# The spectral layer of a four-layer mixing kernel, worked in two halves of the batch

## The diff under test

The order of `TILES` is changed, and every step of layer 3 becomes a function of a half `h` of the batch (16 samples) and a group `s`, called in an order written out for each engine. Steps of the second half stand between those of the first. The images of the first half are stored to `y24d` when they are ready; its 16 samples are projected, added and stored between the steps of the second half's mixing and inverse transforms, on one pair of PSUM banks (`pair = 3`). The 16 samples of the second half follow at the end on four pairs. Transforms use one pair of banks for each step where they had two. The sum of squares and the sum of the image's powers go from GpSimd to VectorE; stores of `y24d` are issued by ScalarE's queue, the first 16 stores of outputs by SyncE's. Nine residual buffers are apart from the spectral tiles, so residuals can be loaded at the beginning of the layer. Functions that are not shown hold the instructions of before on a half (512 elements instead of 1024).

```diff
-TILES = [(s, h) for s in range(SPEC) for h in range(2)]
+TILES = [(s, h) for h in range(2) for s in range(SPEC)]
...
+        ROOM = 9
+        room = [sb(f"room{i}", [128, L]) for i in range(ROOM)]
+        res = [t[0:C, :] for t in room]
+        ys = [t[C:C + C3, :] for t in room]
...
+            for b in range(ROOM):
+                load_x3(b)
+            sp.wait_ge(y_out[0], 16 * 6)
+            for b in range(ROOM):
+                load_y(b)
+            for b in range(BH):
+                sp.wait_ge(added, b + 1)
+                sp.dma_start(out[b], res[b % ROOM]).then_inc(o_out[b % ROOM], 16)
+                n = b + ROOM - 2
+                if n >= ROOM:
+                    load_x3(n)
+                    if n < BH:
+                        load_y(n)
+            sp.wait_ge(y_out[1], 16 * 6)
...
+            def image(h, s):
+                i = at(h, s)
+                pe.wait_ge(icols_turned, 2 * (i + 1))
+                if s:
+                    pe.wait_ge(image_copied, i)
+                complex_product(2, DFT_IFRAC if s < FRAC else DFT_IFFT, zt[i % 2][:, 0, :],
+                                zt[i % 2][:, 1, :], real_only=s >= FRAC).then_inc(image_done, 1)
+            def project(b):
+                pe.wait_ge(ys_in[b % ROOM], 16 * (b // ROOM) + 16)
+                pair = 3 if b < BH else b % 4
+                if b < BH:
+                    if b:
+                        pe.wait_ge(added, b)
+                elif b < BH + 3:
+                    pe.wait_ge(icols_turned, 2 * NT)
+                    pe.wait_ge(image_copied, NT)
                     pe.wait_ge(newspec_done, 2 * NT)
+                else:
+                    pe.wait_ge(added, b - 3)
+                for h in range(2):
+                    last = nc.tensor.matmul(bank[2 * pair + h][0:C, :], c2w[C:C + C3, :],
+                                            ys[b % ROOM][:, HALF * h:HALF * (h + 1)], start=True, stop=True)
+                last.then_inc(conv2_done, 1)
+            for h in range(2):
+                for s in range(SPEC):
+                    rows(h, s)
+                    if s:
+                        spectrum(h, s - 1)
+                spectrum(h, SPEC - 1)
+                plain(h)
+            samples = iter(range(BH))
+            for h in range(2):
+                def between(n):
+                    if h:
+                        for _ in range(n):
+                            project(next(samples))
+                for s in range(SPEC):
+                    new_phase(h, s)
+                    between(1)
+                low_and_high(h, 0)
+                low_and_high(h, 1)
+                between(2)
+                for s in range(SPEC):
+                    new_magnitude(h, s)
+                between(2)
+                for s in range(SPEC):
+                    icols(h, s)
+                    between(1)
+                    if s:
+                        image(h, s - 1)
+                        between(1)
+                image(h, SPEC - 1)
+                between(1)
+            for b in range(BH, NB):
+                project(b)
...
+            def finish_image(h):
+                act.wait_ge(image_power, FRAC * (h + 1))
+                fn(xf[:, 2:2 + FRAC, half(h)], xf[:, 2:2 + FRAC, half(h)], ACT.Sqrt).then_inc(image_abs, 1)
+                act.wait_ge(image_copied, SPEC * (h + 1))
+                for n in range(2 + FRAC, 6):
+                    act.dma_start(quad(y24d, n)[:, half(h)], xf[:, n, half(h)]).then_inc(y_out[h], 16)
+                act.wait_ge(image_abs, h + 1)
+                for n in range(2, 2 + FRAC):
+                    act.dma_start(quad(y24d, n)[:, half(h)], xf[:, n, half(h)]).then_inc(y_out[h], 16)
             for s in range(SPEC):
+                copy_spectrum(0, s)
+                squares(0, s)
+            copy_plain(0)
+            for s in range(SPEC):
+                copy_spectrum(1, s)
+                arctan(0, s)
+            copy_plain(1)
+            for s in range(SPEC):
+                magnitude(0, s)
+            copy_phase(0, 0)
+            copy_phase(0, 1)
+            squares(1, 0)
+            squares(1, 1)
+            for s in range(SPEC):
+                sines(0, s)
+                if s + 2 < SPEC:
+                    copy_phase(0, s + 2)
+            squares(1, 2)
+            squares(1, 3)
+            for s in range(SPEC):
+                arctan(1, s)
+                copy_image(0, s)
+            for s in range(SPEC):
+                magnitude(1, s)
+            finish_image(0)
+            copy_phase(1, 0)
+            copy_phase(1, 1)
+            for s in range(SPEC):
+                sines(1, s)
+                if s + 2 < SPEC:
+                    copy_phase(1, s + 2)
+            for s in range(SPEC):
+                copy_image(1, s)
+            finish_image(1)
+            for b in range(BH, NB):
+                act.wait_ge(added, b + 1)
+                act.dma_start(out[b], res[b % ROOM]).then_inc(o_out[b % ROOM], 16)
...
+                V.tensor_tensor(ta, ta, td, ALU.add).then_inc(power_done, 1)
...
+            def add(b):
+                dve.wait_ge(conv2_done, b + 1)
+                dve.wait_ge(res_in[b % ROOM], 16 * (b // ROOM) + 16)
+                pair = 3 if b < BH else b % 4
+                for h in range(2):
+                    part = res[b % ROOM][:, HALF * h:HALF * (h + 1)]
+                    last = V.tensor_tensor(part, part, bank[2 * pair + h][0:C, :], ALU.add)
+                last.then_inc(added, 1)
+            for s in range(SPEC):
+                turn_rows(0, s)
+            angle(0, 0)
+            turn_rows(1, 0)
+            angle(0, 1)
+            turn_rows(1, 1)
+            quadrant(0, 0)
+            angle(0, 2)
+            turn_rows(1, 2)
+            quadrant(0, 1)
+            angle(0, 3)
+            turn_rows(1, 3)
+            quadrant(0, 2)
+            quadrant(0, 3)
+            angle(1, 0)
+            wrap(0, 0)
+            wrap(0, 1)
+            apply_masks(0)
+            angle(1, 1)
+            wrap(0, 2)
+            wrap(0, 3)
+            mix(0, 0)
+            mix(0, 1)
+            quadrant(1, 0)
+            for s in range(SPEC):
+                new_spectrum(0, s)
+            angle(1, 2)
+            turn_image(0, 0)
+            quadrant(1, 1)
+            turn_image(0, 1)
+            angle(1, 3)
+            turn_image(0, 2)
+            add_powers(0, 0)
+            quadrant(1, 2)
+            turn_image(0, 3)
+            add_powers(0, 1)
+            quadrant(1, 3)
+            samples = iter(range(BH))
+            apply_masks(1)
+            for s in range(SPEC):
+                wrap(1, s)
+                add(next(samples))
+            mix(1, 0)
+            mix(1, 1)
+            for _ in range(2):
+                add(next(samples))
+            for s in range(SPEC):
+                new_spectrum(1, s)
+            for _ in range(2):
+                add(next(samples))
+            for s in range(SPEC):
+                turn_image(1, s)
+                if s >= 2:
+                    add_powers(1, s - 2)
+                add(next(samples))
+                if s:
+                    add(next(samples))
+            for b in samples:
+                add(b)
+            for b in range(BH, NB):
+                add(b)
 def fractional_matrices():
```

More of the change, by code:

```diff
@@ L1093, in layer_3 @@
         magf, mixed = sb("magf", [128, FRAC, NW]), sb("mixed", [128, FRAC, NW])
-        tmp = [[sb(f"tmp{n}{i}", [128, NW]) for n in "abcd"] for i in range(2)]
+        tmp = [sb(f"tmp{n}", [128, SPEC, NH]) for n in "abcd"]
+        angle_new, turns = sb("angle_new", [128, 2, NH]), sb("turns", [128, 2, NH])
         bank = [ctx.enter_context(nc.psum_tensor(f"bank{i}", [128, 512], F32)) for i in range(8)]
[L1097 to L1106, removed]
+        c2w = sb("c2w", [128, C])
+        ROOM = 9
+        room = [sb(f"room{i}", [128, L]) for i in range(ROOM)]
+        res = [t[0:C, :] for t in room]
+        ys = [t[C:C + C3, :] for t in room]
+        dft_in, w_in = sem("dft_in"), sem("l3_weights_in")
+        y_out = [sem(f"y24_out{h}") for h in range(2)]
+        x_in = [[sem(f"l3_x_in{i}{h}") for h in range(2)] for i in range(C3 // QUAD)]
+        res_in, ys_in, o_out = ([sem(f"{n}{i}") for i in range(ROOM)] for n in ("res_in", "ys_in", "out_out"))
         conv2_done, added, waits_passed = sem("conv2_done"), sem("added"), sem("out_waits_passed")
@@ L1156, in _ @@
[L1156 to L1176, removed]
@@ L1178, in _, with load_x3 @@
-            rounds(sp, body)
+            for h in range(2):
+                for n in range(2, 6):
+                    sp.dma_start(xf[:, n, half(h)], quad(x1d, n)[:, half(h)]).then_inc(x_in[n][h], 16)
+            for n in range(2):
+                for h in range(2):
+                    sp.dma_start(xf[:, n, half(h)], quad(x1d, n)[:, half(h)]).then_inc(x_in[n][h], 16)
+            for dst, name in WEIGHTS:
```

(254 more changed lines are left out.)

124 lines of the change are left out of this document (34 added, 90 removed).

## The computation

```python
def _forward(x, ...):                       # layer 3, on 32 samples of 96 channels, 32x32
    x1 = _c1x1(x, conv1_w)                   # 96 -> 24 channels
    ...
    x_0, x_05, x_1 = (x1[:, :C0], x1[:, C0:C1 - C0], x1[:, C1 - C0:C1])     # 8, 8, 8
    ...
    Fre = _frft2d(x_05.astype(C64), angle)
    mag, pha = (jnp.abs(Fre), jnp.angle(Fre))
    mag_out = _c1x1(_c3x3(mag * mask1, mag_s_w, mag_s_b) * mask1 + _c1x1(mag * mask2, mag_f_w, mag_f_b) * mask2, mag_w, mag_b)
    pha_out = _c1x1(pha, pha_w, pha_b)
    Fre_out = jax.lax.complex(mag_out * jnp.cos(pha_out), mag_out * jnp.sin(pha_out))
    ifrft = jnp.abs(_frft2d(Fre_out, -angle))
    fre = jnp.fft.rfft2(x_1)
    fm, fp = (jnp.abs(fre), jnp.angle(fre))
    mo = _c1x1(fm, conv_1_w, conv_1_b)
    po = _c1x1(fp, conv_1_w, conv_1_b)
    x_1o = jnp.fft.irfft2(jax.lax.complex(mo * jnp.cos(po), mo * jnp.sin(po)), s=(H, W))
    x_0o = _c1x1(x_0, conv_0_w, conv_0_b)
    return _c1x1(jnp.concatenate([x_0o, ifrft, x_1o], axis=1), conv2_w)     # 24 -> 96 channels
...
x = x + _L0_conv_ref(_gn(x), ...)
x = x + _L1_conv_ref(_gn(x), ...)
x = x + _L2_conv_ref(_gn(x), ...)
x = x + _L3_conv_ref(_gn(x), ...)
```

## The kernel as it stood

| | |
|---|---|
| time, median of 3 runs | 6204.07 us (6201.74 to 6206.52) |
| the profiled execution's own time | 6200.06 us |
| its span | 6198.1 us |
| TensorE (PE) busy, share of the span | 5056.9 us, 82% |
| VectorE (DVE) busy | 5283.2 us, 85% |
| ScalarE (ACT) busy | 3477.0 us, 56% |
| GpSimd (POOL) busy | 5563.1 us, 90% |

### One profiled run, no edit

One profiled execution on the slowest core, in us unless ns is written; L12 is line 12 of the kernel. 1 busy time (PEld: TensorE's weight loads), 2 busy tenths in 40 slices (PEclk: granted clock), 3 DMA queues, 4 the chain that ended last, 5 costly groups with the idle time before them and its releaser, 6 DMA issues. The chain is left out here.

```text
span 6198.1 us, 55476 instructions
## 1 busy us (share of the span) xinstructions
PE 5056.9 (82%) x11296; PEld 2068.7 (33%) x11296; DVE 5283.2 (85%) x4735; ACT 3477.0 (56%) x4151; POOL 5563.1 (90%) x2410
## 2 busy tenths in 40 slices
PE   5888888888888888888888888888888888886558
PEld 2333333333333333333333333333333333332223
DVE  3899998888899998888999888889999888898373
ACT  3566555666665556666655566665555666655220
POOL 3999999999999999999999999999999999999000
PEclk7999999999999999999999999999999999999775
DMA  3554345434543454344434543454345434552106
GB/s 98 125 128 104 95 115 128 108 98 121 128 110 97 108 127 113 100 115 128 115 95 104 128 116 97 114 128 115 97 101 127 119 97 111 128 122 61 44 17 186
DMA packets 287097, 676.84 MB, mean 109 GB/s; under 512 B 126244, under 2 KB 126788, under 8 KB 284484
## 3 DMA queue, kind: packets, MB, share of 16 engines
q1 hardware_dynamic: 283204, 661.60, 42.8%
q10 hardware_dynamic: 3584, 12.58, 0.7%
HBM read 575.32 MB, written 48.23 MB: 101 GB/s over the span
## 5 line engine op out<-in xcount | busy, mean ns | idle before, releaser
L740 POOL TENSOR_TENSOR state<-du,bt 128x1024 f32<-128x1024 f32 x1536 | 3587.0, 2357 | 39.4 <-PE ypsum L488 38.8
L488 PE MATMUL ypsum<-state,ident 128*128 128x512 f32 x6144 | 2935.0, 616 | 405.8 <-POOL state L748 183.7
L697 ACT ACTIVATE decay<-delta,aneg 128x1024 f32<-128x1024 f32 x1536 | 1703.2, 1112 | 1539.9 <-DVE state L971 1065.2
L965 DVE TENSOR_TENSOR_SCAN state<-decay,state 128x1024 f32<-128x1024 f32 x768 | 1752.2, 2282 | 225.9 <-ACT decay L697 225.9
L965 DVE TENSOR_TENSOR_SCAN decay<-decay,state 128x1024 f32<-128x1024 f32 x768 | 1755.1, 2285 | 174.3 <-ACT decay L697 145.3
L748 POOL TENSOR_TENSOR state<-state,ct 128x1024 f32<-128x1024 f32 x768 | 1810.4, 2357 | 79.6 <-DVE state L965 79.6
L488 PEld LDWEIGHTS ypsum<-state,ident 128*128 128x128 f32 x6144 | 1176.9, 197 | 1929.0 <-issue 1519.1
L971 DVE TENSOR_TENSOR state<-decay,ct 128x1024 f32<-128x1024 f32 x768 | 937.1, 1220 | 62.1 <-DMA ct<-bc_d 7.7
L483 PE MATMUL ypsum<-yn,ident 128*128 128x512 f32 x384 | 295.0, 912 | 377.7 <-ACT yn L638 342.1
L377 PE MATMUL mp<-xpad,r 96*96 96x512 f32 x1152 | 530.9, 597 | 59.0 <-DVE x L930 47.7
L638 ACT ACTIVATE yn<-ypsum 32x1024 f32<-32x1024 f32 x384 | 388.8, 1013 | 26.1 <-PE ypsum L488 21.9
(11 more groups left out here) (180 smaller groups left out, 3586.5 us busy)
## 6 DMA issues: line engine op xcount, KB each, us to landing
bt<-bc_d SPq DMA_DIRECT2D x2048, 128.0 KB, 3.0
ct<-bc_d SPq DMA_DIRECT2D x2048, 128.0 KB, 3.8
du<-r SPq DMA_DIRECT2D x192, 128.0 KB, 3.3
bc_d<-r SPq DMA_DIRECT2D x64, 256.0 KB, 3.1
xin<-in_x SPq DMA_DIRECT2D x32, 384.0 KB, 4.0
du<-xrev SPq DMA_DIRECT2D x96, 128.0 KB, 2.9
du<-xwrap SPq DMA_DIRECT2D x96, 128.0 KB, 2.7
x3d<-x SPq DMA_DIRECT2D x32, 384.0 KB, 5.1
```

Source lines behind the costliest of these rows:

```text
L488: last = nc.tensor.matmul(ypsum[:, HALF * h:HALF * (h + 1)], ident[:, :], state[u % STATE_RING][:, HALF * h:HALF * (h + 1)], start=(m == 0 ...
L697: nc.scalar.activation(decay[u % DECAY_RING][:, :], delta[:, j, :], ACT.Exp, scale=aneg[:, j, n:n + 1]).then_inc(exp_done, 1)
L740: nc.gpsimd.tensor_tensor(state[u % STATE_RING][:, :], du[:, j, :], bt[m][:, :], ALU.mult).then_inc(dbu_done, 1)
L965: V.tensor_tensor_scan(h if pool_weighs(u) else d, d, h, 0.0, ALU.mult, ALU.add).then_inc(scan_done, 1)
```

## Expected

It took the last 401 us as VectorE and TensorE taking turns, with in-order queues: first images back at 6012, plus 108 gives 6120, plus 13, 54.7 and 5 gives 6193, plus 6 gives 6199 us; range 6160 to 6232.

## Measured

New time over old: 0.9969, so close to no change.

The changed kernel took 6184.78 us, the median of 10 runs (6177.69 to 6190.64), against 6203.16 us of the kernel before (10 runs): a ratio of 0.9969, 95% interval 0.9959 to 0.9979. That is 18 us less, where 6199 us had been predicted.

A forecast was written before the change was run, and what follows sets the result against it.

The forecast's parts named there:

- The saving at the end is nearly all paid back earlier: Last layer: 54.8 us of projections leave the end, but the same 64 matmuls cost 27 to 55 us earlier, plus waits.
- what is removed: End of the last layer: 16 projections, 54.8 us, and part of the store and reload of the images.
- The arithmetic of one half beside the matmuls of the other: Last layer: VectorE's arithmetic of one half, above all the 6.55 us reciprocal, lies beside the other half's matmuls; no total saving given.
- The first half's images back for projection: Last layer, first half: following the in-order queues, its images were estimated back for projection at about 6012 us.
- The second half in 108 us: Second half's transforms, moved projections and waits: 90 to 170 us, taken as 108, mostly full clock, ending at 6120 us.
- From the last image to the projections: End of the layer: 13 us to the first projection, 54.7 us of projections at half clock, 5 us to the end.
- The 19.6 us named for before: Kernel before: time from the last image to the first projection, by the end of the last transforms; 13 us expected after.
- The way to slower: Second half: narrow projections between transforms hold TensorE at half clock throughout, some 50 us more, 6245 us; slower overall had chance 0.27.
- where 6 had been added: Whole kernel: the median was taken to lie 6 us above the profile's span, turning 6193 into 6199 us.
- The way to faster: Last layer: fewer stalls in the first half, full clock in the second, 6165 us; faster overall had chance 0.38.

## Review

### Why the change was worth 18 us, and where the prediction missed

The main cause: VectorE no longer waits for the layer's weights before its first instruction. With nothing of the change but that wait, moved behind the first transposes, the layer of the kernel before fell from 400.9 to 388.3 us, 12.6 of the 20.3 us by which the whole change shortens it (to 380.6 us). By the medians it is 17 us of 18, but the layers ahead differ by some us from one execution to the next, so the shares here go by the layer's own time. The projections that were moved away from the end, which the change is about, gave nothing: with the changed kernel's halves and all 32 projections put back to the end the layer took 380.2 us.

The other 8 us came with the two halves, counted from the kernel before with the wait moved to the changed kernel with all projections at the end. The transforms end 3.4 us earlier, and the projections begin 4.5 us sooner behind them (8.8 us against 13.3). What in the rewrite gave them is not separated. A sum on GpSimd that lay on the chain of waits before, 2.36 us, is now VectorE's; and before, four loads of residuals are issued between the stores of the last images, which took 8.26 us, where with the residuals loaded at the beginning and half the images stored earlier the last store took 2.34 us. Nor was the changed kernel run with the wait put back, so the 12.6 us are those of the kernel before.

Point by point:

- "The saving at the end is nearly all paid back earlier" was right, and more than nearly. The end lost 54.6 us of projections. The 15 moved ones ahead of the last transform took 37.3 us of TensorE; it was idle for 8.6 us before the first of them and for 3.1 us in two later waits for adds on the single pair of banks; and three of the phase matmul groups between them ran at half clock, about 6 us. They filled about 7.5 us of waits for VectorE and ScalarE that TensorE has when all projections stand at the end. That is 47.5 us, by the rows, of the 48.1 us by which the second half, from its first phase matmul to its last transform, is longer than with all projections at the end (113.9 us against 65.8). Another 5.3 us are the way from the last transform to the projections, where the last images' store now stands beside stores of outputs and loads of residuals (7.84 us against 2.34).
- The prediction listed what is removed: 16 projections at the end and part of the store and reload of the images. The start of the layer is not in it. That is the step that failed. Before, VectorE's first transposes began 20.5 us after the layer's first load, because its first instruction waited for six weight loads that it did not need yet; TensorE paused for 10 us on the chain of waits, and its clock fell. With the wait moved it was 10.0 us, and in the changed kernel 9.7. The row for it stood in the trace of before, a memset with 28.36 us of idle time ended by the DMA of the last weight, and the prediction does not name it. The arithmetic of one half beside the matmuls of the other, which it named without a price, is part of the 3.4 us by which the transforms end earlier.
- The first half's images back for projection 215 us after the layer's start: mis-sized, 203.1 us. The estimate gives no working, so which wait was taken too long stays open; its error is about the 10.7 us by which the first transposes came earlier. The store and reload took 5.8 us (2.34 and 3.43).
- The second half in 108 us, most of it at full clock: 103.4 us. The clock was 0.53 for the first 24.4 us, 0.89 for the next 37.3, 0.57 for 6.5 and 1.00 for the last 37.1, so the size was nearly right, though "mostly full clock" fails for the first quarter and for those 6.5 us.
- From the last image to the projections 13 us, then 54.7 us, then 5: measured 14.1, 54.9 and 5.0. The 19.6 us named for before were too long: the chain of waits leaves TensorE at 6064.03, but the last transform ended at 6070.88, 12.8 us before the first projection. So this way did not shorten by 6.6 us, as the sum had it, but grew by 1.3.
- The way to slower, with TensorE at half clock all through the second half, did not come: from 6073.5 on, between transforms, the clock stayed at 1.00. But the mechanism is there, in the 24.4 us at 0.53. With every projection run through all 128 rows instead of 24, on the same columns, the layer took 345.5 us, 35 less; 17 of these lie in the second half's transforms and 18 in the last projections.

The terms behind the first half were good to 5 us. The layer was taken 15 us too long, 12 of them in the first half. That the median came out only 14 us low is in part luck: in the trace the layers ahead took 5 us longer than the sum had them, and the median lies 2 us above the span where 6 had been added. The way to faster, "fewer stalls in the first half and full clock in the second", came by half: the first half was shorter, the second was not all at full clock. The forecast of 5 us less rests on work paid back, which held, and missed the earlier start.

VectorE still waits where the halves overlap, because each queue is in order. Its waits in the changed kernel between 5828 and 6005 us (engine, line, waited for: us in total, times, longest):

```profile
DVE tmpc L1491 <- ACT tmpb L1364: 15.0, 4, 10.8
DVE mixed L1520 <- PE bank L1189: 9.1, 1, 9.1
DVE zt L1471 <- PE bank L1189: 5.1, 1, 5.1
DVE tmpa L1477 <- ACT tmpd L1358: 4.5, 1, 4.5
```

The arctangent of the second half stands behind an image copy of the first in ScalarE's queue: one such wait is 10.8 us. What another order would gain was not run.

### What to carry to other kernels

Work moved off the end gained nothing here, because the engine that does it was busy for 57 of 66 us at the new place too: price it on that engine's chain there, and put the same work back alone before you credit it. A large rewrite can hold a small line that does most: look at the first instruction of a stage and at what it waits for. A stretch in which an engine is never idle can still run at half clock: read the granted clock beside the busy share, as filling the rows of the projections was worth 35 us, more than the whole change. In an in-order queue, work that depends on a DMA round trip is worth trying behind what does not depend on it; here that gave 4.5 us in one trace.

### What the runs showed of the hardware

TensorE's granted clock was 0.50 (1.2 GHz) through 54.92 us of projections without a pause, 24 rows by 96 columns, 0.86 us for each of the 64. With the weights padded with zeros to 128 rows and the whole tile as the moving operand the clock rose to 1.00 (2.4 GHz) after the first sample, and the first nine samples took 17.89 us, 1.99 us each, where a sample had taken 3.43 (54.92 over 16). Whether the rows count or what stands in them is not separated: the added rows held the residual and zeros against zero weights. Between full transforms the narrow projections ran at 1.00 as well (1.95 us for four), but a projection and the eight matmuls behind it took 5.51 us there, and 5.15 us with all rows.

The Trainium skill, "TensorE: Matmul & The Clock Gate", section "What's actually happening", has the clock follow how busy the engine has been. The pause of 10 us with a slow transform behind it agrees. If busy is read as the trace's busy time, the narrow projections, 100% busy and at half clock, do not agree, and here the measurement decides. The Trainium skill, same page, section "Why this matters for your kernels", says that a matmul of 32 rows takes as long as one of 128; at equal clock the four matmuls of a sample nearly agree (1.95 us with 24 rows, 1.88 with 128).
